# Post-norm attention and mixture-of-experts block on eight cores: one group of expert weights moves from GpSimd to ScalarE and VectorE, and the closing norm is cut in three

### What is the reference?

```python
# x: (4, 1024, 256); 16 heads of 16; 64 routed experts, top 8, hidden 64; 2 shared experts, hidden 512
x = layernorm(x + attention(x))          # block-sparse mask: own block of 128, and block 0 is global
probs = softmax(xf @ router_w + router_b)
tw, ti = top_k(probs, 8);  tw = tw / sum(tw)
routed = sum_e  gate_e(tw, ti)[:, None] * (silu(xf @ w1[e] + b1[e]) @ w2[e] + b2[e])
shared = sum_s  silu(xf @ sw1[s] + sb1[s]) @ sw2[s] + sb2[s]
x = layernorm(x + routed + shared)       # all inputs float32
```

### What was edited?

GpSimd splits groups 0 to 3, ScalarE and VectorE groups 4 to 9, a piece with each chunk from chunk 6 on; the late loads now begin with group 6. The quarters of an early load wait for three, six and eight split steps instead of four, eight and ten. The closing norm treats its tiles as (0, 1), 2 and 3: ScalarE scales tiles 0 and 2 and issues the store of tile 2, GpSimd scales tile 1, VectorE tile 3.

```diff
--- before.py
+++ after.py
@@ -54,7 +54,7 @@
     NS = NC - NR
     TOPK = 8
     PE_GATES = 4
-    POOL_GROUPS = 5
+    POOL_GROUPS = 4
     EPS = 1e-5
     _, BW = bias_rows.shape
     B_OUT, B_ROUTER, B_SHARED = 3 * D, 4 * D, 4 * D + E
@@ -291,7 +291,7 @@
         s_dn, s_end = sem("down_done"), sem("output_tile_done")
         s_z2, s_bs2, s_ba2 = sem("ln2_sum_ready"), sem("ln2_stats"), sem("ln2_mean_var")
         s_std2, s_rstd2, s_nm2 = sem("ln2_std"), sem("ln2_rstd"), sem("ln2_shift")
-        s_n2 = [sem(f"ln2_done{h}") for h in range(2)]
+        s_n2 = [sem(f"ln2_done{t}") for t in range(NT)]
         s_out = sem("output_stored")
         SETUP_DVE = 5
         WARM_UPS, WARM_COLS = 64, 128
@@ -305,7 +305,7 @@
         X_HALF = [slice(512 * n, 512 * n + 512) for n in range(L // 512)]
         W_PIECES = [slice(n, n + 512) for n in range(0, GW, 512)]
         NP = len(W_PIECES)
-        PIECE_AFTER = (0, NP, 2 * NP, 2 * NP + 2)
+        PIECE_AFTER = (0, NP - 1, 2 * NP - 2, 2 * NP)
         HALF_TOKS = [slice(Q // 2 * h, Q // 2 * h + Q // 2) for h in range(2)]
 
         LOGITS_CHUNK, EXP_CHUNK, TOP_CHUNK, GATES_CHUNK, ROWS_CHUNK = 1, 2, 2, 4, 5
@@ -319,8 +319,10 @@
         BIAS_SPLITS = [slice(0, 2 * D), slice(2 * D, 3 * D)]
         LATE_BIAS = slice(3 * D, BW)
 
-        SPLIT_CHUNK = 8
+        SPLIT_CHUNK = 6
         LAST_PIECES = (NG - POOL_GROUPS) * NP
+
+        END_TILES = [slice(0, 2), slice(2, 3), slice(3, NT)]
 
         LATE = [(rwraw, rwh[:, :, :], rwl[:, :, :]), (b2raw, b2h, b2l)]
         LATE += [(wa[:, k, W_COLS[3]], wah[:, k, W_COLS[3]], wal[:, k, W_COLS[3]]) for k in range(KD)]
@@ -407,8 +409,8 @@
                     sp.dma_start(spread[n % 4][HALF * a:HALF * a + HALF, :, :],
                                  rows.unsqueeze(0).to_broadcast([HALF, 4, Q])).then_inc(s_spread[n % 4], 16)
 
-            for t in range(NT):
-                sp.wait_ge(s_n2[t // 2], t % 2 + 1)
+            for t in (0, 1, 3):
+                sp.wait_ge(s_n2[t], 1)
                 sp.dma_start(out[:, t, :], y[:, t, :]).then_inc(s_out, 16)
             sp.wait_ge(s_out, NT * 16)
 
@@ -461,6 +463,9 @@
             pool.wait_ge(s_late_low, len(LATE))
             for g in range(POOL_GROUPS):
                 split_group(g)
+            pool.wait_ge(s_rstd2, 1)
+            pool.tensor_scalar(y[:, 1, :], y[:, 1, :], mv[:, 1, 0:1], rstd[:, 1:2], ALU.subtract, ALU.mult)\
+                .then_inc(s_n2[1], 1)
 
         @block.scalar
         def _(act):
@@ -608,15 +613,18 @@
 
             act.activation(hs[0][:, 0:1], eps[:, 1:2], ACT.Sqrt).then_inc(s_warm, 1)
 
-            for h in range(2):
-                act.wait_ge(s_ba2, 2 * h + 2)
-                act.activation(std[:, 2 * h:2 * h + 2], mv[:, 2 * h:2 * h + 2, 1], ACT.Sqrt, bias=eps[:, 1:2])\
-                    .then_inc(s_std2, 1)
-                if h == 0:
+            for n, tiles in enumerate(END_TILES):
+                act.wait_ge(s_ba2, tiles.stop)
+                act.activation(std[:, tiles], mv[:, tiles, 1], ACT.Sqrt, bias=eps[:, 1:2]).then_inc(s_std2, 1)
+                if n == 0:
                     act.wait_ge(s_nm2, 1)
-                    for t in range(2):
-                        act.activation(y[:, t, :], y[:, t, :], ACT.Identity, bias=nmr[:, t:t + 1],
-                                       scale=rstd[:, t:t + 1]).then_inc(s_n2[0], 1)
+                    act.activation(y[:, 0, :], y[:, 0, :], ACT.Identity, bias=nmr[:, 0:1], scale=rstd[:, 0:1])\
+                        .then_inc(s_n2[0], 1)
+            act.wait_ge(s_nm2, 2)
+            act.activation(y[:, 2, :], y[:, 2, :], ACT.Identity, bias=nmr[:, 2:3], scale=rstd[:, 2:3])\
+                .then_inc(s_n2[2], 1)
+            act.wait_ge(s_n2[2], 1)
+            act.dma_start(out[:, 2, :], y[:, 2, :]).then_inc(s_out, 16)
 
         @block.vector
         def _(dve):
@@ -876,9 +884,14 @@
                     dve.wait_ge(s_bs2, t + 1)
                     dve.bn_aggr(mv[:, t, :], bst[:, t, :]).then_inc(s_ba2, 1)
 
-            def last_scale(h):
-                dve.wait_ge(s_std2, h + 1)
-                dve.reciprocal(rstd[:, 2 * h:2 * h + 2], std[:, 2 * h:2 * h + 2]).then_inc(s_rstd2, 1)
+            def last_scale(n):
+                tiles = END_TILES[n]
+                dve.wait_ge(s_std2, n + 1)
+                dve.reciprocal(rstd[:, tiles], std[:, tiles]).then_inc(s_rstd2, 1)
+
+            def shift(t):
+                dve.scalar_tensor_tensor(nmr[:, t:t + 1], mv[:, t:t + 1, 0], -1.0, rstd[:, t:t + 1], ALU.mult, ALU.mult)\
+                    .then_inc(s_nm2, 1)
 
             last_sum(0)
             last_sum(1)
@@ -888,16 +901,18 @@
             last_scale(0)
             last_stats((2,))
             dve.wait_ge(s_rstd2, 1)
-            dve.scalar_tensor_tensor(nmr[:, 0:2], mv[:, 0:2, 0], -1.0, rstd[:, 0:2], ALU.mult, ALU.mult)\
-                .then_inc(s_nm2, 1)
+            shift(0)
+            last_mean_var((2,))
             last_sum(3)
             last_stats((3,))
-            last_mean_var((2, 3))
+            last_mean_var((3,))
             last_scale(1)
             dve.wait_ge(s_rstd2, 2)
-            for t in range(2, NT):
-                dve.tensor_scalar(y[:, t, :], y[:, t, :], mv[:, t, 0:1], rstd[:, t:t + 1], ALU.subtract, ALU.mult)\
-                    .then_inc(s_n2[1], 1)
+            shift(2)
+            last_scale(2)
+            dve.wait_ge(s_rstd2, 3)
+            dve.tensor_scalar(y[:, 3, :], y[:, 3, :], mv[:, 3, 0:1], rstd[:, 3:4], ALU.subtract, ALU.mult)\
+                .then_inc(s_n2[NT - 1], 1)
 
         @block.tensor
         def _(pe):
```

### What did one profiled run look like?

The page is one execution under the profiler, slowest core; times in us unless marked ns, Lnnn a source line. Parts: engine busy times, 40 slices in busy tenths (PEclk is TensorE's granted clock), DMA queues, the critical chain, the costliest instruction groups (busy, mean ns, idle before and its releaser), DMA issues.

```text
span 187.0 us, 4811 instructions; the slowest of 8 cores (185.7 to 187.0 us)
## 1 busy us (share of the span) xinstructions
PE 174.4 (93%) x1988; PEld 119.4 (64%) x1988; DVE 127.6 (68%) x256; ACT 108.4 (58%) x174; POOL 62.5 (33%) x91
## 2 busy tenths in 40 slices
PE   5989988999999996999999999999999999999980
PEld 5735655555566775866776766676576667666770
DVE  6567989998984547687524698667796755445573
ACT  2447423856576746797545666586686645544641
POOL 8003999999797979900000000000000000000000
PEclk9999999999999999999999999999999999999997
DMA  4994659613323232354017999940859920000003
GB/s 97 134 394 146 144 125 198 229 61 116 112 90 122 84 112 95 119 79 163 0 30 203 220 220 216 290 203 2 223 188 217 218 55 0 4 0 0 0 4 112
DMA packets 10629, 23.48 MB, mean 126 GB/s; under 512 B 1352, under 2 KB 2312, under 8 KB 9968
## 3 DMA queue, kind: packets, MB, share of 16 engines
q1 hardware_dynamic: 10128, 21.87, 44.3%
q0 software_dynamic: 336, 0.79, 1.8%
q10 hardware_dynamic: 144, 0.52, 1.7%
HBM read 20.16 MB, written 0.66 MB: 111 GB/s over the span
## 4 chain that ended last, share of the span: by engine, by line
PE 77%; DVE 10%; DMA 6%; ACT 2%; issue 2%; SPq 1%; DVEq 0%
PE ps L914 58%; DVE mx L678 6%; PE ps L1094 5%; DMA xk<-x_keys 4%; PE ps L925 2%; PE ps L1066 2%; PE ps L1023 2%; DMA qs<-xk 2%; PE ps L1078 2%; PE ps L1042 1%; PE ps L1026 1%; PE ps L939 1%; DVE rows L694 1%; PE ps L1190 1%; DVE gx L678 1%
## 5 line engine op out<-in xcount | busy, mean ns | idle before, releaser
L914 PE MATMUL ps<-gh,probs 128*128 128x256 f16 x320 | 54.4, 273 | 0.0
L914 PE MATMUL ps<-xh,gh 128*128 128x512 f16 (+1 forms) x172 | 47.8, 364 | 0.7 <-ACT xh L535 0.7
L566 ACT ACTIVATE wa<-ps,bcol 128x512 f32<-128x512 f32 x40 | 27.3, 686 | 31.5 <-PE ps L914 31.5
L914 PE MATMUL ps<-gl,probs 128*128 128x256 f16 x160 | 43.6, 273 | 0.0
L914 PEld LDWEIGHTS ps<-gh,probs 128*128 128x128 f16 x320 | 31.3, 98 | 11.3 <-DVE probs L802 0.2
L520 ACT ACTIVATE probs<-ps 128x1024 f32<-128x1024 f32 (+1 forms) x24 | 21.9, 951 | 8.9 <-PE ps L1078 8.9
L914 PE MATMUL ps<-xh,gl 128*128 128x512 f16 (+1 forms) x86 | 24.3, 364 | 0.0
L914 PEld LDWEIGHTS ps<-xh,gh 128*128 128x128 f16 x172 | 16.6, 98 | 11.2 <-ACT xh L535 1.2
L439 POOL TENSOR_TENSOR gl<-graw,gh 128x512 f16<-128x512 f32 x20 | 22.7, 1169 | 0.0
L678 DVE TENSOR_REDUCE mx<-ps 128x2 f32<-128x512 f32 x32 | 20.4, 686 | 2.4 <-PE ps L1023 2.2
L800 DVE TENSOR_TENSOR probs<-xk,probs 128x512 f16<-128x512 f32 x32 | 21.9, 685 | 0.1
(11 more groups left out here) (166 smaller groups left out, 255.9 us busy)
## 6 DMA issues: line engine op xcount, KB each, us to landing
graw<-w_ffn SPq DMA_DIRECT2D x5, 1024.0 KB, 6.9
graw<-w_ffn SPq DMA_DIRECT2D x20, 256.0 KB, 3.1
ks<-gate_rows SPq DMA_DIRECT2D x6, 512.0 KB, 10.9
qs<-gate_rows SPq DMA_DIRECT2D x4, 512.0 KB, 13.1
last_spread<-gate_rows SPq DMA_DIRECT2D x4, 512.0 KB, 14.5
wa<-w_attn SPq DMA_DIRECT2D x2, 256.0 KB, 7.4
xk<-x_keys ACTq DMA_DIRECT2D x1, 512.0 KB, 6.5
xk<-x_keys SPq DMA_DIRECT2D x1, 512.0 KB, 8.4
```

The source lines that it names most:

```text
L566: act.activation(hs[c % 4], ps[:, c % U_BANKS, :], ACT.Silu, bias=bcol[:, c:c + 1], scale=1.0 / (SX * SW)).then_inc(s_silu, 1)
L914: last = pe.matmul(dst, s, m, start=start and n == 0, stop=stop and n == len(terms) - 1, skip_group_check=skip)
```

### What were the times without the change?

| | us |
|---|---|
| median of 3 runs (lowest to highest) | 189.75 (189.37 to 189.96) |
| the profiled execution | 188.75 |
| its span on the slowest core (all cores) | 187.0 (185.7 to 187.0) |
| busy TensorE / VectorE / ScalarE / GpSimd | 174.4 / 127.6 / 108.4 / 62.5 |
| chain that ended last: TensorE / VectorE / DMA | 77% / 10% / 6% |

### What was expected?

TensorE, working without a gap from about 86 us to 181.8 us, was taken to bound this stretch; 189.75 + 3.05 (stall) - 0.5 (shorter close) = 192.3 us, range 190.2 to 193.5 us.

### Faster or slower?

Slower: a run takes 2.0% more time than it did.

The changed kernel takes 193.28 us (median of 6 runs, 191.62 to 194.0); the kernel before took 189.86 us as the median of six beside them. The ratio is 1.0197, with a 95% interval of 1.0154 to 1.024: about 3.7 us slower. The ratios leave out a few disturbed executions of 191 to 216 us (one of the kernel before here, three of it and one with the pieces put back to chunk 8 in the experiments), while the medians count every execution.

A forecast was written before the change was run, and what follows sets the result against it.

The forecast's parts named there:

- An earlier issue does not bring an earlier landing: Load queue, served in order: group 6's load, issued at 104.74 us behind unmoved spreads, still lands at about 122.3 us.
- The stall is the landing plus the catch-up less the slack of TensorE: Chunk 15's second product: VectorE finishes its low half at 124.95 us, TensorE wants it at 121.9, stalling about 3.05 us.
- The stall costs its own length, once: TensorE at chunk 15: the stall adds 3.05 us to the kernel a single time, as later loads have slack.
- The close gives back about 0.5 us: VectorE's last chain: one aggregation (0.15 us) and one of two scalings (0.37 us) leave it, about 0.5 us shorter.
- The sixth group: Weight splitting on VectorE and ScalarE: both have room for one more group each; no time was added for it.

### Why the prediction had the direction right and the size too small

**The main cause.** The changed kernel is 3.7 us slower because work was moved forward and the weight load that it needs was not. ScalarE and VectorE begin the pieces of each weight group at chunk 6 instead of 8, so the first late load (now group 6) is wanted at chunk 14 instead of 16, 5.2 us sooner. It is issued sooner too (104.56 us for 110.08), but behind 4 MB of gate spreads that have not moved, and lands when it did before (119.1 to 122.4 us on the five cores of the kernel before on which ScalarE waited for it, 119.1 to 121.8 us on the eight of the changed one). ScalarE waits 4.8 to 7.4 us, in program order with everything else that it does, and TensorE stands still for 0.8 to 3.5 us; behind the stall, on some cores, its clock falls to half and costs 1.7 us more. With the pieces put back to chunk 8, and nothing else, the ratio to the kernel before is 0.998 instead of 1.020. With the load put in front of one of the spreads, and the pieces still at chunk 6, it is 0.998 as well.

**An earlier issue does not bring an earlier landing.** The prediction said that the queue is served in order and the load still lands at about 122.3 us. The slowest core's landed at 121.8, the others' at 119.1 to 121.6. Issued at 109.35 instead of 104.56, with the same spreads ahead, it landed in the same stretch. Right, though the eight landings spread over 2.7 us, and the forecast value is that of the latest one. The Trainium skill, "DMA: Bandwidth & Descriptors", section "Queues, rings and completion order", says that each DMA engine takes descriptors in the order of its ring; by that rule this load waits for the spreads, and the runs agree (1 MB less ahead brought its landing from 119.1 to 121.8 us to 115.6 to 119.0 us). The page adds that a later transfer can complete its writes ahead of an earlier one. With 1 MB less in front of it the load gained 3 us and not 4.8; while it was under way, bytes of the spread behind it moved too, and how much of the difference that makes, no run here shows.

**The stall is the landing plus the catch-up less the slack of TensorE: 3.05 us.** On the slowest core it was 3.45 us, with a wait of 7.41 us where 7.1 was forecast. Right in mechanism, 0.4 us small. The eight cores spread from 0.8 to 3.5 us, since the load lands at other times on each.

**The stall costs its own length, once.** This is the step that failed: the prediction let the matmuls behind the stall cost what they always cost, so a term of the sum was missing. Behind the stall the granted clock was at half (1.2 GHz) for about 3 us on three of eight cores, and the same 402 matmuls took 59.19 us instead of 57.51: 1.68 us more on the slowest core, and on none of the cores that kept their clock. With 2.2 us of useless matmuls in the gap the clock stayed at full on all eight cores, and the ratio fell from 1.0197 to 1.0121. The forecast of +2.55 us is near what this kernel without the clock fall shows (1.21% of 189.3 is +2.3 us). The changed kernel's +3.7 us (189.86 x 1.0197 = 193.6 us) lies 0.1 us above the range, whose upper end was 193.5 us, and the median of its own six runs, 193.28, lies inside; so the miss shows less in the time than in the term that was left out. The Trainium skill, "TensorE: Matmul & The Clock Gate", section "Part 1: The HAM clock gate", says that the gate has only two levels, 1.2 and 2.4 GHz, set by how busy the array has been; the trace agrees (two matmuls of 512 columns take 0.59 or 1.06 us, and around the stall the clock reads 0.50 or 1.00 but for stretches with a change in them).

**The close gives back about 0.5 us.** The kernel before with only the new close measured 0.9964 (0.9941 to 0.9986), -0.7 us, so the total is right within the interval. Its make-up is not: the forecast took 0.15 us for an aggregation and 0.37 us for a scaling off VectorE's last chain. The chain from the last sum to the end of the last scaling went from 2.39 to 2.08 us, all of it the scaling (0.73 us to 0.41); the last reciprocal starts 1.46 us behind the last sum's start either way. That the total came out is partly luck.

**The sixth group and the earlier load quarters show no cost.** With pieces from chunk 8, the four groups on GpSimd, the new quarters and the new close together measure 0.998 (0.993 to 1.003). The close alone measures 0.996, and the two intervals overlap, so nothing is seen of the rest; a cost of up to about 1 us would not be seen.

**The sum.** Between the two profiled executions the spans differ by 3.8 us: stall 3.45, clock 1.68, close -0.6 (7.76 to 7.14 us from its first sum to the end), and -0.9 because the slowest core of the changed kernel had ended the piece of chunk 9 that much earlier than the slowest core of the kernel before (104.54 for 105.43). That last term is chance and not the change: within the one execution of the kernel before the cores issued their first late load at 108.4 to 110.1 us. The sum is 3.6; 0.2 us is left unexplained.

### What carries over to other kernels?

Work that is moved forward needs its data forward too: look for what the data's transfer queues behind, since issuing it sooner changed nothing here while the same 4 MB were ahead of it; here two positions in a loop (chunk 6 or 8) or one place in the order of issue decided 2%. Price a stall of a busy TensorE like this one (2 to 3.5 us) at its length plus what the clock may cost behind it (1.7 us here), and with eight cores take the worst core and not the typical one. A rearrangement of the last dependent chain gains only what it takes off the longest path behind the last matmul: here one scaling (0.31 us on VectorE) and not the aggregation, which had been hidden.

### What did the runs show of the hardware?

- Whether the clock fell did not go by the length of the stall alone: it fell after 2.1, 2.3 and 3.5 us, and stayed after 2.0, 2.3, 2.5 and 2.8 us, in one execution of one kernel. Where it fell it cost the same on each core, 1.67 or 1.68 us. What decides between the two is open. One of the eleven executions of the kernel before had a core with a mean granted clock of 0.984 and a span of 190.4 us beside seven of 185.5 to 186.0 us, so this change is not the only way to such a time; no trace of it was kept.
- The half clock showed once TensorE was busy again: on core 7 the first matmuls behind the stall still ran at full speed, for 1 us (the stall ended at 124.44, half clock from about 125.5 us), and on cores 0 and 5 the first two of 256 columns already took 0.59 and 0.60 us where two at full speed take 0.39.
- 2.2 us of matmuls whose result nobody reads, in the gap, kept the full clock on all eight cores, and made the kernel about 1.4 us faster.
- A load of 1 MB that was issued at 104.2 to 105.6 us or at 108.5 to 109.5 us behind the same 4 MB of spreads (about 215 GB/s while these were served) landed at 119.1 to 121.8 us or, on the seven cores that waited for it, at 119.6 to 121.3 us.
